# Head outputs of an attention stage by PSUM bank, and a new order at its end

**Profiler page.** One profiled execution on the slowest core, in us unless ns is written; L12 is line 12 of the kernel. 1 busy time (PEld: TensorE's weight loads), 2 busy tenths in 40 slices (PEclk: granted clock), 3 DMA queues, 4 the chain that ended last, 5 costly groups with the idle time before them and its releaser, 6 DMA issues.

```text
span 1286.6 us, 19489 instructions
## 1 busy us (share of the span) xinstructions
PE 1126.5 (88%) x7164; PEld 905.4 (70%) x7164; DVE 705.0 (55%) x1156; ACT 569.3 (44%) x1032; POOL 662.7 (52%) x453
## 2 busy tenths in 40 slices
PE   3799989999789999965887699989879989999997
PEld 3577758888677888754775567767657766888886
DVE  3566543333458787787896655544546564233323
ACT  4367543333344344322222457643346754333333
POOL 1577224666334445433787567414267722666664
PEclk8899989999989999986898999989999999999999
DMA  3740013444201110010000550031073011333332
GB/s 94 197 132 2 19 43 86 115 114 114 90 21 44 55 33 33 13 37 0 1 1 1 151 162 16 2 95 41 17 205 108 2 34 48 115 108 106 107 107 78
DMA packets 42025, 88.32 MB, mean 69 GB/s; under 512 B 6976, under 2 KB 14144, under 8 KB 41696
## 3 DMA queue, kind: packets, MB, share of 16 engines
q1 hardware_dynamic: 41952, 87.33, 23.4%
HBM read 73.55 MB, written 13.76 MB: 68 GB/s over the span
## 4 chain that ended last, share of the span: by engine, by line
PE 72%; DVE 15%; POOL 5%; ACT 4%; issue 2%; DMA 0%; POOLq 0%; SPq 0%; DVEq 0%; ACTq 0%
PE PS L371 16%; PE PS L373 15%; PE PS L372 15%; PE PS L1129 7%; PE PS L1142 4%; PE PS L1112 3%; PE PS L1394 2%; PE PS L1150 2%; PE PS L1120 2%; DVE AF L340 1%; POOL AR L538 1%; POOL AF L523 1%; PE PS L1367 1%; DVE AR L1755 1%; DVE AF L341 1%
## 5 line engine op out<-in xcount | busy, mean ns | idle before, releaser
L371 PE MATMUL PS<-h_hi_t,AR 128*128 128x512 f32 x560 | 223.9, 400 | 18.0 <-ACT AF L767 11.7
L372 PE MATMUL PS<-h_lo_t,AR 128*128 128x512 f32 x560 | 221.3, 395 | 0.0
L373 PE MATMUL PS<-h_hi_t,AR 128*128 128x512 f32 x560 | 221.0, 395 | 0.0
L574 POOL TENSOR_TENSOR AR<-AF,AR 128x256 fp32r<-128x256 f32 (+1 forms) x122 | 129.2, 1060 | 177.3 <-ACT AR L839 145.7
L1732 DVE TENSOR_TENSOR AF<-AF,PS 128x512 f32<-128x512 f32 x98 | 67.4, 688 | 268.4 <-ACT AF L854 267.9
L538 POOL TENSOR_TENSOR AR<-AF,col 96x1024 fp32r<-96x1024 f32 x96 | 184.3, 1921 | 54.4 <-PE PS L1129 54.4
L581 POOL TENSOR_TENSOR AF<-AF 128x512 f32<-128x512 f32 x78 | 129.7, 1663 | 133.9 <-DVE AF L1732 124.2
L854 ACT ACTIVATE AF<-PS 128x512 f32<-128x512 f32 x106 | 63.6, 600 | 256.1 <-PE PS L373 256.1
L1595 DVE TENSOR_REDUCE AF<-PS 128x8 f32<-128x1024 f32 x96 | 117.5, 1224 | 88.2 <-PE PS L1112 88.1
L371 PEld LDWEIGHTS PS<-h_hi_t,AR 128*128 128x128 f32 x560 | 107.1, 191 | 44.5 <-ACT AF L767 13.0
L371 PE MATMUL PS<-AR 128*128 128x512 f32 x308 | 127.4, 414 | 7.6 <-POOL AR L574 4.9
(11 more groups left out here) (214 smaller groups left out, 2076.0 us busy)
## 6 DMA issues: line engine op xcount, KB each, us to landing
AF<-in_ffn_w SPq DMA_DIRECT2D x53, 256.0 KB, 4.1
AF<-cw_tab SPq DMA_DIRECT2D x52, 256.0 KB, 3.9
turned<-AF SPq DMA_DIRECT2D x24, 512.0 KB, 4.8
AF<-turned SPq DMA_DIRECT2D x36, 256.0 KB, 4.4
AR<-turned SPq DMA_DIRECT2D x36, 256.0 KB, 4.5
AF<-in_ffn_w SPq DMA_DIRECT2D x53, 128.0 KB, 2.0
AF<-in_gqa_w SPq DMA_DIRECT2D x8, 640.0 KB, 4.7
AF<-in_ffn_w SPq DMA_DIRECT2D x8, 384.0 KB, 3.1
```

What stands on the lines that cost most here:

```text
L371: pe.matmul(dst, wh, mh, start=start and i == 0, stop=False)
L372: pe.matmul(dst, wh, ml, start=False, stop=False)
L373: last = pe.matmul(dst, wl, mh, start=False, stop=stop and i == len(sides) - 1)
L574: pool.tensor_tensor(w_lo_t[:, s, part], src, f32(w_hi_t[:, s, part]), ALU.subtract).then_inc(lo, 1)
```

**Timings so far.**

| what | value |
|---|---|
| median of 3 runs | 1284.44 us (1284.3 to 1287.43) |
| the profiled execution | 1288.41 us, its span 1286.6 us |
| busy share: TensorE, VectorE, ScalarE, GpSimd | 88%, 55%, 44%, 52% |
| attention stage, first logits to last residual add | 368 to 571 us |
| busy in 520 to 542 us (one group): TensorE, VectorE, ScalarE, GpSimd | 20.25, 18.07, 10.23, 7.58 us |
| busy in 542 to 565 us (the last group) | 18.31, 19.81, 6.72, 10.45 us |
| granted TensorE clock in these two stretches | 1.00 and 0.85 |

**Task.**

```python
def _L1_xattn_ref(text_hidden, vision_tokens, vision_mask, Wq, Wk, Wv, Wo):
    N_HEADS = 16
    N_KV_HEADS = 8
    HEAD_DIM = 128
    ...
    q = (text_hidden @ Wq).reshape(B, T_text, N_HEADS, HEAD_DIM).transpose(0, 2, 1, 3)
    k = (vision_tokens @ Wk).reshape(B, T_vis, N_KV_HEADS, HEAD_DIM).transpose(0, 2, 1, 3)
    v = (vision_tokens @ Wv).reshape(B, T_vis, N_KV_HEADS, HEAD_DIM).transpose(0, 2, 1, 3)
    k = jnp.repeat(k, GROUPS, axis=1)
    v = jnp.repeat(v, GROUPS, axis=1)
    scores = jnp.einsum('bhtd,bhsd->bhts', q, k) / scale
    scores = jnp.where(mask, scores, -jnp.inf)
    attn = jax.nn.softmax(scores, axis=-1)
    ...
    out = jnp.einsum('bhts,bhsd->bhtd', attn, v)
    out = out.transpose(0, 2, 1, 3).reshape(B, T_text, N_HEADS * HEAD_DIM)
    return out @ Wo

def _L1_ffn_ref(x, gate_w, up_w, down_w):
    # _mx_linear: x and w are rounded to fp8 in blocks of 32 with a scale each, then x @ w.T
    gate = _mx_linear(x2d, gate_w)
    up = _mx_linear(x2d, up_w)
    h = jax.nn.silu(gate) * up
    out = _mx_linear(h, down_w)
    ...

# the whole: four pairs of attention and feed-forward, each x = x + f(_layernorm(x))
x = x + _L0_xattn_ref(...)
x = x + _L0_ffn_ref(...)
x = x + _L1_xattn_ref(_layernorm(x, axis=-1), ctx_1024, mask_BxS2_bf1, L1_xattn_Wq, ...)
x = x + _L1_ffn_ref(_layernorm(x, axis=-1), L1_ffn_gate_w, L1_ffn_up_w, L1_ffn_down_w)
...
```

**Change tried.**

- The head outputs leave PSUM in four pieces of one bank (two batches of 128 tokens) in place of two pieces of two banks, on ScalarE and on VectorE, in every group. TensorE signals each bank, and the next group's logits wait bank by bank. The output product of a half waits for its two banks.
- GpSimd does the softmax's normalisation ahead of the low part of the output weights.
- In the last group `mx_end` of chunk 6 is no longer done ahead of `mx_front` of chunk 7, but behind the last head outputs. `mx_end` of chunk 7 now stands between the residual adds of half 0 and half 1.

```diff
--- before.py
+++ after.py
@@ -262,6 +262,9 @@
         def half(u):
             return slice(u * H, (u + 1) * H)
 
+        def quarter(x):
+            return slice(x * 2 * S, (x + 1) * 2 * S)
+
         def wait_x(eng, p, u):
 
             if p == 0:
@@ -647,9 +650,9 @@
                                 qw_s[:, s]).then_inc(qw_r, 1)
 
                 def head(g, s, first=False, qkv=True, o=True):
+                    norm(g)
                     if o and not first:
                         split_o(g + 1, 1 - s)
-                    norm(g)
                     if qkv:
                         split_qk(g + 2, s)
                     mx_round(g, s)
@@ -973,11 +976,11 @@
                         act.activation(lp_t[:, u].rearrange("p b h k -> p (b h k)"),
                                        PS[:, 4 + 2 * u:6 + 2 * u, :].rearrange("p a b -> p (a b)"),
                                        ACT.Copy).then_inc(l_pT, 1)
-                    for u in range(2):
-                        act.wait_ge(l_av, 2 * g + u + 1)
+                    for x in range(4):
+                        act.wait_ge(l_av, 4 * g + x + 1)
                         act.activation(
-                            lo_hi_t[:, :, half(u)].rearrange("p h (b t) -> p b h t", b=4),
-                            PS[:, 4 + 2 * u:6 + 2 * u, :].rearrange("p a (b h t) -> p (a b) h t", b=2, h=2),
+                            lo_hi_t[:, :, quarter(x)].rearrange("p h (b t) -> p b h t", b=2),
+                            PS[:, 4 + x, :].rearrange("p (b h t) -> p b h t", b=2, h=2),
                             ACT.Copy).then_inc(l_ohi, 1)
 
                 def first_qk(u):
@@ -1372,7 +1375,7 @@
 
                     pe.wait_ge(lo_lo, g + 1)
                     for u in range(2):
-                        pe.wait_ge(l_olo, 2 * g + u + 1)
+                        pe.wait_ge(l_olo, 4 * g + 2 * u + 2)
                         for m in range(KC):
                             mm = product(pe, PS[:, 2 * m + u, :],
                                          [(*w(s, LQ + h * D + m * P, P), lo_hi_t[:, h, half(u)],
@@ -1385,9 +1388,9 @@
                     for u in range(2):
                         if u == 1:
                             pe.wait_ge(lv_ev, g + 1)
-                        if not first:
-                            pe.wait_ge(l_olo, 2 * g - 1 + u)
                         for b in range(4):
+                            if b % 2 == 0 and not first:
+                                pe.wait_ge(l_olo, 4 * g - 3 + 2 * u + b // 2)
                             c = slice((4 * u + b) * S, (4 * u + b) * S + S)
                             for h in range(2):
                                 o = (b % 2) * 256 + h * P
@@ -1416,7 +1419,8 @@
                             o = (b % 2) * 256
                             mm = pe.matmul(PS[:, 4 + 2 * u + b // 2, o:o + 256], lv_t[:, s, 4 * u + b, :],
                                            lp_t[:, u, b].rearrange("p h k -> p (h k)"), start=True, stop=True)
-                        mm.then_inc(l_av, 1)
+                            if b % 2 == 1:
+                                mm.then_inc(l_av, 1)
 
                 qkv(0, 0, first=True)
                 head(0, 0, first=True)
@@ -1856,17 +1860,17 @@
                                           ALU.add).then_inc(l_sum, 1)
                         dve.wait_ge(l_sum, n + 1)
                         dve.reciprocal(l_rc[:, u, :], l_sm[:, u, :]).then_inc(l_rcp, 1)
-                    if not first:
+                    if not first and not last:
                         mx_end(g - 1, 1 - s)
                     if not last:
                         v_masked(g + 1, 1 - s)
                     mx_front(g, s, i)
-                    for u in range(2):
-                        dve.wait_ge(l_ohi, 2 * g + u + 1)
+                    for x in range(4):
+                        dve.wait_ge(l_ohi, 4 * g + x + 1)
                         dve.tensor_tensor(
-                            lo_lo_t[:, :, half(u)].rearrange("p h (b t) -> p b h t", b=4),
-                            PS[:, 4 + 2 * u:6 + 2 * u, :].rearrange("p a (b h t) -> p (a b) h t", b=2, h=2),
-                            f32(lo_hi_t[:, :, half(u)]).rearrange("p h (b t) -> p b h t", b=4),
+                            lo_lo_t[:, :, quarter(x)].rearrange("p h (b t) -> p b h t", b=2),
+                            PS[:, 4 + x, :].rearrange("p (b h t) -> p b h t", b=2, h=2),
+                            f32(lo_hi_t[:, :, quarter(x)]).rearrange("p h (b t) -> p b h t", b=2),
                             ALU.subtract).then_inc(l_olo, 1)
 
                 v_masked(0, 0)
@@ -1877,8 +1881,10 @@
                     head(2 * i + 1, 1, i)
                 head(6, 0, 3)
                 head(7, 1, 3, last=True)
-                mx_end(G2 - 1, 1)
+                mx_end(G2 - 2, 0)
                 for u in range(2):
+                    if u == 1:
+                        mx_end(G2 - 1, 1)
                     dve.wait_ge(l_out, 15 + u)
                     for m in range(KC):
                         s = dve.tensor_tensor(X[:, m, half(u)], PS[:, 2 * m + u, :], X[:, m, half(u)], ALU.add)
```

**Predicted.** TensorE was taken to bound the attention heads, nearly gapless except when logits waited for VectorE's low parts. Gains of 4.2 us at boundaries and 1.0 at the end, 5.2 off 1284.44, gave 1279.3 us, range 1276.8 to 1282.6.

**Effect.** The kernel needs nearly the same time, 0.35% less.

The kernel with the change takes 1283.71 us (median of 12 runs, 1280.8 to 1285.37). The kernel before, run beside it, takes 1288.47 us (12 runs, 1284.3 to 1292.12). The ratio is 0.9965, with a 95% interval of 0.9949 to 0.9981: 4.5 us faster (0.35% of 1288.47), between 2.4 and 6.6 us; the two medians differ by 4.8. The first three of those twelve runs are the ones whose median, 1284.44 us, the prediction started from. The spans of the two profiled executions differ by 1286.6 - 1282.1 = 4.5 us too.

The account below looks back on a forecast made before the run.

Parts of the forecast that it names:

- The main cause of the gain: At seven head boundaries, the next logits start about 0.6 us sooner after VectorE's first one-bank subtraction: 4.2 us in all.
- GpSimd's earlier normalisation: In the middle heads, GpSimd normalising the softmax earlier was claimed to shorten no wait that TensorE shows.
- The end of the attention stage: After the last head outputs, reordered chunk ends and no wait for GpSimd's rounding finish the residual adds about 1.0 us sooner.
- the last quantisation front: In the last group, this VectorE work was to end about 2.9 us sooner, with chunk 6's end moved from ahead of it.
- the sum: Over the whole kernel, 4.2 us at the boundaries plus 1.0 at the attention stage's end: 5.2 us off 1284.44.
- the base: The whole time of the kernel before, taken as 1284.44 us, from which the forecast gain was subtracted.
- The strongest way to a slower kernel: ScalarE and VectorE's doubled instruction costs outlast the 0.3 us head start per boundary; chunk 6 delays the residual: 1287 us.

**Why the prediction was right on the boundaries and wrong on the time.**

**The main cause of the gain: right.** The kernel is faster because the next group's logits (the first products of an attention group) wait for a first piece of one PSUM bank from VectorE where they waited for one of two banks. That takes 3.9 us out of the attention stage. The forecast was 0.6 us at each of seven boundaries, 4.2 us in all. Measured: TensorE's seven waits fell from 8.3 to 4.4 us. With the change by bank alone and nothing else of the edit, the waits were also 4.4 us, and the stretch from the first logits to the last residual add fell from 203.0 to 199.1 us. With VectorE's pieces by bank and ScalarE's left in halves it was 199.2 us. So this gain is VectorE's granularity alone. GpSimd's earlier normalisation was forecast to shorten no wait; with it undone the waits were 4.4 us too, and the stretch was 198.3 instead of 198.1 us.

**The end of the attention stage: right in its size, wrong in its worth.** The forecast was 1.0 us from the new order of the last quantisation steps. The stage did end 1.0 us sooner beyond the boundaries' 3.9 (198.1 against 199.1 us with the banks alone), at the steps that were forecast: from low parts to residual adds without a wait for GpSimd. One term of it was off without consequence: the last quantisation front (VectorE's first steps on a weight chunk) ended 2.5 us sooner against the last group's logits, not 2.9, as a small step of it (128x24) took 0.67 instead of 0.18 us while GpSimd was normalising. The gain needs both parts: the new order without the banks gave 0.2 us. The step that failed is the one that followed it: the sum carried this microsecond to the end of the program, as if the next stage only shifted. The next stage, with the same code, grew from 134.4 to 135.9 us. Its first two blocks of products lay at a granted clock of 0.52 and 0.54 instead of 0.61 and 1.00, which cost 2.0 us, 0.5 of it won back later. When a 1 us transpose was put in by hand to end the attention stage about 1 us later again, the next stage fell to 134.8 us, and the sum of both was 333.9 us, as with the whole change (334.0). With the banks alone the sum was 333.8 us. By the end of the next stage the order of the end brings nothing, and the whole change brings 337.4 - 334.0 = 3.4 us. These lengths come from one profiled execution of each kernel; the three that had the microsecond at the end had a next stage of 135.8 to 135.9 us, and the five that did not had one of 134.4 to 134.8 us.

**The size of the change: near, in part by luck.** 5.2 us were forecast and 4.5 us measured, with 2.4 to 6.6 as the interval. In the profiled executions the 4.5 us are 3.4 us from the two stages and 1.6 - 0.5 = 1.1 us from stretches in which no instruction was changed, so that part is no gain of the change. The whole times of the variants point to less as well. The whole change without GpSimd's order was 0.9981 of the kernel before (0.9965 to 0.9997), about 2.4 us of 1287.2, and the banks alone 0.9988 (0.9972 to 1.0003). With the 1 us transpose put in at the end it was 1.0 (0.9984 to 1.0016), which the stretches up to the next stage do not account for.

**The time itself: wrong.** 1279.3 us was forecast (the sum gives 1279.24) with a range up to 1282.6, and 1283.71 measured. The step that failed is the base: the sum was taken off 1284.44, the median of three runs, and the range of 5.8 us was drawn around it. Twelve runs of the kernel before, these three among them, have a median of 1288.47 us and reach from 1284.3 to 1292.12, so the base was 4.0 us too low. The profiled execution of the kernel before had already taken 1288.41 us. A range has to hold that spread as well as the doubt about the change. In a later set of 31 runs of the kernel before, the spread goes with the granted clock averaged over the run: 11 runs at 0.958 average 1284.7 us, 12 at 0.955 average 1287.8, and 6 at 0.952 or 0.953 average 1291.0. With the change, 5 runs at 0.955 average 1282.6 and 7 at 0.951 to 0.953 average 1284.7. At the same 0.955 that is 5.2 us apart, but no run of the change had the 0.958 that 11 of those 31 runs of the kernel before had. That fits a gain that is partly paid back in clock; these groups do not prove it. The Trainium skill, "TensorE: Matmul & The Clock Gate", section "What's actually happening", says of the array's clock that "the default state is throttled, and activity releases the throttle", and that the number of matmuls at the lower clock varies between runs of one kernel; by that, executions of one program should differ in time, and the runs here agree.

**The strongest way to a slower kernel, 1287 us by the cost of twice as many instructions, did not come.** Four pieces of one bank took 2.48 us on VectorE and two pieces of two banks 2.47 us, back to back. ScalarE did pay for its smaller pieces, 4 x 0.60 against 2 x 1.02 us in a group, but no wait at a boundary grew by it. The Trainium skill, "VectorE: DVE Perf Modes", section "The perf-mode tier table", lists tensor-tensor work with a PSUM operand in the single-speed tier; the same number of elements took VectorE the same time in four pieces as in two, which agrees with one speed for both sizes.

What stays open: why the clock falls and rises where it does in the next stage's first products. Keeping TensorE busy through 12 us of the 14.3 us pause ahead of them held the clock at 1.00 there, but it fell 1.3 us before the first block, in the second of two waits of 2.6 us. That block then ran at 0.50 all the same, and the next stage took 135.8 us.

**What to carry to other kernels.**

When an engine comes late to a chain of pieces and the consumer works through them in order, make the first piece small: here that took 0.56 us out of each of seven waits and cost 0.01 us of VectorE's 2.5. The pieces of an engine that the consumer does not wait for need not be made smaller: on ScalarE they cost 0.3 us in a group and gained nothing at the boundaries. Follow a gain at the end of a stage into the next stage before counting it: work that moves by a microsecond may meet another granted clock, and a delay of the same size put in by hand is a test of whether the gain lasts. Where an effect is below half a per cent, measure stretches between fixed points of the trace beside the whole time, and take the range of a forecast from many runs of the kernel before, not from three.

**What the runs showed that was not expected.**

- A next stage of 135.8 to 135.9 us followed in the three kernels whose attention stage ended a microsecond sooner by the new order, and one of 134.4 to 134.8 us in the other five. Over the two stages together it was 333.8 to 334.2 us in five kernels whose attention stages took from 198.1 to 199.2 us.
- The clock stayed at 0.50 through a fully busy block of products (582.3 to 587.5 us). It had been 1.00 during 12 us of filler work that ended 6.4 us ahead of that block, and fell at 581.0 us, in the second of two waits of 2.6 us: filler that ends some microseconds before the products does not ensure that they get the full clock.
- Parts of the program that no edit touched took between 580.8 and 585.3 us in eight profiled executions (from the next stage's first residual add to the end), a spread as large as the change's whole gain.
- A copy of 128x768 on VectorE took 0.56 us with GpSimd idle and 2.05 us while GpSimd normalised the softmax for most of it.
